# Four graph layers on one core: the first layer's mixing product in three fp32r passes, with the first edge work moved behind the second norm

### What is the reference?

```python
h = jnp.maximum(_layernorm(x, axis=-1), 0.0)
# first layer, adj = (marked edges + eye) / row sums
h = h @ W + b
out = diffusion_weights[0] * h
cur = h
for i in range(3):
    cur = adj @ cur
    out = out + diffusion_weights[i + 1] * cur
x = x + relu(out)
# second layer: attention over edges, 8 heads, on relu(norm(x))
# third layer: mean over neighbours and two projections, normed over nodes
# fourth layer: agg = segment_sum(h[dst] * edge_weight, src); x + agg @ weight.T
```

### Which lines change?

The mixing product is split in high and low fp32r parts: ScalarE casts `hwb` and `poly2` to their high parts, VectorE subtracts for the low parts, and TensorE runs three passes instead of one fp32 product. The parts lie in tiles that are free then (`xT_part`, `cube_part`). VectorE's two products for the first edge parts (`scaled_part(1, 0, 4)` and `high_part(0)`) go from before the mixing's end to behind the second norm; the three edge tiles between the score vectors go behind the transposes, so that five stand there; ScalarE's `low_tiles` are cut into other pieces. Semaphore increments that nothing waited for are dropped.

```diff
+        hwb_part = [part[:].rearrange("p k n -> p (k n)").rearrange("p (t d) -> p t d", t=NT) for part in xT_part]
+        poly2_part = cube_part
...
# ScalarE
-            low_tiles(2, 7)
+            low_tiles(2, 3)
+            act.wait_ge(S["hwb_ok"], 1)
+            nc.scalar.copy(hwb_part[0][:, 0, :], hwb[:, 0, :]).then_inc(S["hwb_hi"], 1)
+            act.wait_ge(S["prod1_pe"], 1)
+            for t in range(NT):
+                act.wait_ge(S["poly2_ok"], t + 1)
+                nc.scalar.copy(poly2_part[0][:, t, :], poly2[:, t, :]).then_inc(S["poly2_hi"], 1)
+            low_tiles(3, 4)
+            act.wait_ge(S["hwb_ok"], 2)
+            nc.scalar.copy(hwb_part[0][:, 1, :], hwb[:, 1, :]).then_inc(S["hwb_hi"], 1)
...
-            low_tiles(7, 8)
+            low_tiles(4, 6)
             act.wait_ge(S["tuT_pe"], 1)
             nc.scalar.copy(tuT[:], bank[3][0:SW, 0:N]).then_inc(S["tuT_ok"], 1)
+            low_tiles(6, 8)
...
# VectorE
-            dve.wait_ge(S["ew_ok"], 1)
-            scaled_part(1, 0, 4)
+            for t in range(NT):
+                dve.wait_ge(S["poly2_hi"], t + 1)
+                nc.vector.tensor_tensor(poly2_part[1][:, t, :], poly2[:, t, :], poly2_part[0][:, t, :].bitcast(F32), ALU.subtract
+                                        ).then_inc(S["poly2_lo"], 1)
             dve.wait_ge(S["hw_pe"], 2)
             nc.vector.scalar_tensor_tensor(out=hwb[:, 1, :], in0=bank[7][:], scalar=rs[:, 0, 1:2], in1=b0_b, op0=ALU.mult, op1=ALU.add
                                            ).then_inc(S["hwb_ok"], 1)
-            high_part(0)
+            for t in range(NT):
+                dve.wait_ge(S["hwb_hi"], t + 1)
+                nc.vector.tensor_tensor(hwb_part[1][:, t, :], hwb[:, t, :], hwb_part[0][:, t, :].bitcast(F32), ALU.subtract).then_inc(S["hwb_lo"], 1)
...
             layernorm_dve(1, relu=False)
+            dve.wait_ge(S["ew_ok"], 1)
+            scaled_part(1, 0, 4)
+            high_part(0)
             dve.wait_ge(S["v_pe"], 1)
...
# TensorE
-            pe.wait_ge(S["poly2_ok"], NT)
+            for k, i in ((0, 0), (0, 1), (1, 0), (1, 1)):
+                pe.wait_ge(S["hwb_hi"], k + 1)
+                pe.wait_ge(S[("poly2_hi", "poly2_lo")[i]], NT)
+                for t in range(NT):
+                    nc.tensor.matmul(bank[MIX + t][:], poly2_part[i][:, k, t * P:(t + 1) * P], hwb_part[0][:, k, :],
+                                     start=(k + i == 0), stop=False)
+            pe.wait_ge(S["hwb_lo"], NT)
             for t in range(NT):
                 for k in range(NT):
-                    if t == 0:
-                        pe.wait_ge(S["hwb_ok"], k + 1)
-                    last = nc.tensor.matmul(bank[MIX + t][:], poly2[:, k, t * P:(t + 1) * P], hwb[:, k, :], start=(k == 0), stop=(k == NT - 1))
+                    last = nc.tensor.matmul(bank[MIX + t][:], poly2_part[0][:, k, t * P:(t + 1) * P], hwb_part[1][:, k, :],
+                                            start=False, stop=(k == NT - 1))
                 last.then_inc(S["mix_pe"], 1)
...
             for k in range(KT):
                 score_vectors(k, k + 1)
-                if k < 3:
-                    weigh_edges(k, k + 1)
...
             transpose_h(1, "h1T_pe")
             pe.wait_ge(S["rdeg_ok"], 1)
             row_of(bank[1], lambda t: rdeg[:, t:t + 1]).then_inc(S["rdegb_pe"], 1)
-            weigh_edges(3, 5)
+            weigh_edges(0, 5)
```

More of the change, by code:

```diff
@@ L204, in gnn_program @@
                      "ld_cols", "ld_a", "ld_wsT", "node1_ok", "node_ids", "eye_ok", "eyew_ok", "x2_beta", "pick_ok",
-                     "zero_ok", "ew_ok", "hot_ok", "srcw0_ok", "counted", "srcw1_ok", "srcw2_ok",
+                     "zero_ok", "ew_ok", "hot_ok", "srcw0_ok", "srcw1_ok", "srcw2_ok",
                      "counts_pe", "cnt_act", "cntT_pe", "cntT_ok", "d_ok", "dT_pe", "sym_ok", "dinv_ok", "rsum_ok", "y2s_ok", "dw3_hi", "dw3_lo", "cube_hi", "cube_lo", "linear_ok",
-                     "prod1_pe", "poly1_ok", "poly1_hi", "poly1_lo", "prod2_pe", "poly2_ok", "mask_ok", "rdeg_ok", "rdegb_pe", "cntmean_ok",
+                     "prod1_pe", "poly1_ok", "poly1_hi", "poly1_lo", "prod2_pe", "poly2_ok", "poly2_hi", "poly2_lo", "hwb_hi", "hwb_lo", "mask_ok", "rdeg_ok", "rdegb_pe", "cntmean_ok",
                      "h0T_pe", "hw_pe", "hwb_ok", "mix_pe", "mixrelu_ok", "sum0_ok", "nmean0_ok",
-                     "sq0_ok", "v_pe", "vb_pe", "vb_ok", "h0T_ok", "h1T_pe", "h1T_hi", "h1T_lo", "ws_hi", "ws_lo", "wr_hi", "wr_lo",
+                     "sq0_ok", "v_pe", "vb_ok", "h0T_ok", "h1T_pe", "h1T_hi", "h1T_lo", "ws_hi", "ws_lo", "wr_hi", "wr_lo",
                      "w3_hi", "w3_lo", "l2r_pe", "v_hi", "v_lo", "tu_pe", "tu_ok", "tuT_pe", "tuT_ok", "tuT_lo",
@@ L215, in gnn_program @@
                      "bnsd_ok", "y_ok", "yT_pe", "weighed_pe", "mat_hi", "mat_lo", "h_hi0", "h_hi1", "h_lo", "agg3_pe",
-                     "agg3_hi", "agg3_lo", "l3_pe", "x_ok", "warm_ok", "stored", "dve_own", "pool_own"):
+                     "agg3_hi", "agg3_lo", "l3_pe", "x_ok", "stored", "dve_own", "pool_own"):
             sem(name)
@@ L366, in _ @@
             act.wait_ge(S["zero_ok"], 1)
-            nc.scalar.activation(warm[:], eps_s[:], ACT.Sqrt).then_inc(S["warm_ok"], 1)
+            nc.scalar.activation(warm[:], eps_s[:], ACT.Sqrt)
             for t, name in enumerate(("ln0_h_act", "ln0_h_dve")):
@@ L413, in _ @@
             layernorm_act(1)
-            nc.scalar.activation(warm[:], eps_s[:], ACT.Exp).then_inc(S["warm_ok"], 1)
+            nc.scalar.activation(warm[:], eps_s[:], ACT.Exp)
             for j in range(2):
@@ L830, in count_edges @@
                                 last.then_inc(S["counts_pe"], 1)
-                            elif g == CHUNKS[c][1] - 1 and i == 1 and half == NT - 1:
-                                last.then_inc(S["counted"], 1)
             def weigh_edges(a, b):
```

### Where does the old version spend its time?

How to read it: one execution, slowest core, us unless ns; L and a number is a source line. 1 busy time by engine, 2 the same in 40 slices (tenths; PEclk the granted TensorE clock), 3 DMA queues, 4 the chain that set the end, 5 groups by cost and what they waited for, 6 DMA issues and landing times.

```text
span 109.9 us, 1989 instructions
## 1 busy us (share of the span) xinstructions
PE 100.5 (91%) x727; PEld 81.4 (74%) x727; DVE 80.4 (73%) x199; ACT 64.6 (59%) x141; POOL 43.6 (40%) x45
## 2 busy tenths in 40 slices
PE   5799999999999499897999999969999999989990
PEld 2276675463699387485999998969999998869890
DVE  3799989999382945999977998986454859953241
ACT  3769674497684701999999206958924577322200
POOL 6499300000009799900047940299930019700000
PEclk9999999999999999999999999999999999999999
DMA  2899999940000000000000000000000000000014
GB/s 58 291 342 423 364 393 403 406 160 3 3 0 0 0 6 0 0 0 0 0 0 6 0 0 0 0 6 0 0 3 0 6 0 3 0 0 0 6 46 145
DMA packets 5002, 8.44 MB, mean 77 GB/s; under 512 B 1152, under 2 KB 1408, under 8 KB 4992
## 3 DMA queue, kind: packets, MB, share of 16 engines
q1 hardware_dynamic: 4704, 7.79, 19.5%
q10 hardware_dynamic: 288, 0.52, 1.3%
HBM read 7.79 MB, written 0.52 MB: 76 GB/s over the span
## 4 chain that ended last, share of the span: by engine, by line
PE 58%; DVE 27%; ACT 7%; issue 4%; DMA 2%; DVEq 0%; ACTq 0%
PE bank L844 14%; PE bank L827 6%; PE bank L920 5%; PE bank L1059 5%; PE bank L1067 5%; PE bank L1092 5%; PE bank L876 3%; PE bank L954 3%; ACT w_l L436 2%; PE bank L865 2%; DMA edges_i<-in_edges 2%; PE bank L1027 2%; DVE dst_hot L539 2%; DVE src_hot L539 2%; DVE h_low L533 2%
## 5 line engine op out<-in xcount | busy, mean ns | idle before, releaser
L844 PE MATMUL bank<-src_w,dst_hot 128*128 128x256 bf16 x136 | 23.7, 275 | 0.0
L844 PE MATMUL bank<-src_hot,dst_hot 128*128 128x256 bf16 x68 | 18.7, 275 | 0.0
L290 POOL TENSOR_TENSOR src_w<-src_hot,ew_part 128x512 bf16<-128x512 bf16 x12 | 12.6, 1046 | 10.4 <-DVE h L519 9.0
L284 POOL TENSOR_TENSOR w_low<-w_l,w_high 128x512 fp32r<-128x512 f32 x8 | 11.2, 1404 | 11.7 <-ACT w_high L486 9.6
L844 PEld LDWEIGHTS bank<-src_w,dst_hot 128*128 128x128 bf16 x136 | 13.1, 97 | 2.1
L359 ACT ACTIVATE src_w<-src_hot,ew_lo 128x256 bf16<-128x256 bf16 x26 | 11.7, 568 | 0.0
L827 PEld LDWEIGHTS bank<-dst_hot,src_hot 128*128 128x128 bf16 x68 | 6.4, 98 | 4.3 <-DVE src_hot L539 2.5
L827 PE MATMUL bank<-dst_hot,src_hot 128*128 128x256 bf16 x68 | 8.8, 279 | 0.8 <-DVE src_hot L539 0.8
L428 ACT ACTIVATE w_l<-prod,tu 128x256 f32<-128x256 f32 x16 | 7.1, 495 | 2.1 <-DVE zmax L675 2.1
L314 POOL TENSOR_TENSOR wl_low<-w_l2l,wl_high 128x512 fp32r<-128x512 f32 x4 | 5.4, 1359 | 6.6 <-ACT wl_high L444 6.4
L865 PE MATMUL bank<-w_l,prod 128*128 128x512 f32 x16 | 8.0, 591 | 0.0
(11 more groups left out here) (203 smaller groups left out, 249.6 us busy)
## 6 DMA issues: line engine op xcount, KB each, us to landing
w_l<-in_w SPq DMA_DIRECT2D x1, 1024.0 KB, 7.8
w_l<-in_ws SPq DMA_DIRECT2D x1, 1024.0 KB, 9.8
probs<-in_ws_T SPq DMA_DIRECT2D x1, 1024.0 KB, 12.0
w_l2l<-in_wl_T SPq DMA_DIRECT2D x1, 1024.0 KB, 12.3
w_l<-in_w_T SPq DMA_DIRECT2D x1, 1024.0 KB, 13.7
w_l<-in_wr_T SPq DMA_DIRECT2D x1, 1024.0 KB, 7.1
rows_s<-in_rows SPq DMA_DIRECT2D x1, 794.0 KB, 11.3
x<-in_x ACTq DMA_DIRECT2D x2, 256.0 KB, 3.2
```

The source lines that it names most:

```text
L284: nc.gpsimd.tensor_tensor(w_part[1][:, k], raw[:, k], w_part[0][:, k].bitcast(F32), ALU.subtract).then_inc(S[low_ok], 1)
L290: last = nc.gpsimd.tensor_tensor(src_w[i][:, g], src_hot[:, g], ew_part[:, i, 2 * g:2 * g + 2].unsqueeze(1).broadcast_to([P, N, 2]), ALU.mult)
L844: last = nc.tensor.matmul(halves(2)[:, half, :], dst_hot[:, e // 2, half * P:(half + 1) * P, e % 2], src_w[part][:, e // 2, :, e % 2], sta ...
```

### How fast was the old version?

| | before |
|---|---|
| median of 3 runs | 111.69 us (111.6 to 113.08) |
| the profiled execution | 111.67 us, span 109.9 us |
| TensorE matmuls, busy | 100.5 us (91%) |
| VectorE, busy | 80.4 us (73%) |
| ScalarE, busy | 64.6 us (59%) |
| GpSimd, busy | 43.6 us (40%) |
| TensorE on the chain that ended last | 58% |
| VectorE on it | 27% |
| granted clock of TensorE, mean | 1.0 of full speed |

### Did it help?

Change in run time: +3.2%.

| | before | after |
|---|---|---|
| median of 4 runs | 111.75 us (111.6 to 113.08) | 115.73 us (115.28 to 117.23) |
| ratio to before | | 1.032 (95% interval 1.021 to 1.043) |
| the profiled execution | 111.67 us, span 109.9 us | 117.23 us, span 115.5 us |
| TensorE matmuls, busy | 100.5 us | 104.9 us |
| VectorE, busy | 80.4 us | 83.6 us |

The change made the kernel slower by 3.2%.

A forecast was written before the change was run, and what follows sets the result against it. The prediction took the path through the second norm, VectorE's edge products, rdeg and the tiles behind it as bounding: +0.15 +2.04 +0.3 = +2.5 us, 114.2; likeliest 114.3 us, range 112.6 to 117.0.

The forecast's parts named there:

- little was to be had at the mixing: Mixing before the second norm: passes wait for ScalarE's cast and VectorE's subtraction, ending at 28.9, the second half 0.2 us earlier.
- The way in which the time could have ended on the other side: At mixing: cast and subtraction hidden, mixing ends 1 to 2 us earlier, repaying VectorE's moved work, 112.0 us; faster given 0.05.
- VectorE's products, put behind the norm, bring `rdeg` back to where it was: Behind the second norm: two edge products, 2.44 us, put v_high at 35.1 against 34.95, +0.15 us; chain to rdeg equally long.
- GpSimd was to stretch the products: VectorE's edge products behind the second norm: sharing with GpSimd may stretch them by some tenths, +0.3 us in the sum.
- three more tiles behind `rdeg` cost 2.04 us: On TensorE behind rdeg: five edge tiles follow instead of two, 2.04 us more on the path.
- The clock: TensorE's wait of about 4 us may lower its clock; five tiles cost up to 3 us more, 117; three in ten.

### Why was the prediction right in direction and in part of the mechanism, and where it fell short?

The main cause of the measured 3.2% is the new order of work behind the second norm. With the move of the edge work alone, and mixing left as it was, the kernel took 116.15 us, as slow as with the whole change (115.73); with three of the five tiles put in the gap ahead of the wait for `rdeg` (VectorE's reciprocal degrees, which the row of degrees on TensorE needs), and nothing else altered, it took 111.43. The kernel before took 111.75 us, and 111.93 where it was run again beside these two. Behind `rdeg`, where the order tells, 4.65 us were lost: 2.05 by three more tiles standing there, 2.60 by TensorE's clock, which fell while it waited.

- **That little was to be had at the mixing: right.** It was said that the passes wait for a cast and a subtraction, so that mixing ends only 0.2 us earlier. It ended 3.59 us behind the start of `hwb`'s second half, against 3.64 before, 0.05 us earlier. Of the two it was the cast that held it: eight matmuls began at 28.48, when it was done, and the subtraction, over at 29.15, was in time for the last four at 29.52. With the three passes but without the move the median of ten runs was 113.08 us, 1.0% above before, and in the trace the stretch from that start to the end was 84.33 us against 84.40: the passes bring no gain, and they don't make the loss. The way in which the time could have ended on the other side, both of them hidden, did not come about. One reading of the profile was wrong: that half of `hwb` did not start when its projection was done, but 0.24 us later, when VectorE had finished an edge product; with the product moved it starts 0.03 us behind. So the move gained some 0.2 us ahead of mixing, which the forecast did not have.
- **That VectorE's products, put behind the norm, bring `rdeg` back to where it was: right.** Forecast was 0.15 us later; from the start of that half of `hwb` it was 12.06 - 11.97 = 0.09 us. GpSimd was to stretch the products by 0.3 us; they took 1.22 and 1.23 us, against 1.22 before, so this term of the sum was nothing.
- **That three more tiles behind `rdeg` cost 2.04 us: right.** With TensorE kept busy by matmuls of zeros, so that the clock stayed up, the stretch from `rdeg` to the scores took 4.16 us against 2.11 before.
- **The clock: the step that failed.** Its fall was seen as possible, was given three chances in ten, and was left out of the likeliest sum. In the profile of the changed kernel it fell from 2.4 to 1.2 GHz while TensorE stood idle, and the five tiles took 5.50 us and the degree rows 1.22, where at full clock they took 3.40 and 0.71: 2.61 us, close to the 3 us set as its price. Every run of the changed kernel showed a mean granted clock of 0.955 or 0.97. The Trainium skill, "TensorE: Matmul & The Clock Gate", section "Part 1: The HAM clock gate", says that the lower level is the default and that it is activity that lifts it; the trace agrees, with 0.50 over the idle end of the gap and 1.00 again between 44 and 45 us, with the tiles running from 40.34. The profile of before gave a reason for more weight, though no proof: its own wait at that place, the longest of TensorE in it, was 1.6 us at full clock, and the forecast made it about 4.
- **What came back later was not in the sum.** From the first matmul of the scores to the end the changed kernel took 69.66 us, 0.66 less than before. With the move alone 0.36 came back, with the passes and ScalarE's new pieces alone 0.77. In the two traces with the old pieces an edge product of VectorE took 1.72 us on the chain of waits in the attention (58.87 to 60.59 before); in the four with the new ones it is not on the chain and took 1.22 us. No run changed the pieces alone, so that they are the cause is not shown.

In sum -0.05 at mixing, +0.14 up to `rdeg`, +4.65 behind it (2.05 order, 2.60 clock) and -0.66 later make +4.08 us, or some 3.9 with what was gained ahead of `hwb`; between the medians it is 3.98. The forecast was +2.5, with a range that had room for the clock. With the clock kept up the trace shows +1.42 us, so the terms that the forecast did add up came to about 1 us too much (the stretch by GpSimd, and what came back later), and that made up for part of the missing clock: so much of its closeness is luck.

### What carries over to other kernels?

Filler work of an engine is worth what its place is worth: before moving it, ask what that engine will do in the old place, and whether the new place is ahead of or behind the next wait on the chain. The same tiles cost nothing ahead of the wait for `rdeg` and 2 us behind it. And a gap that opens on TensorE can have a second price, the clock of what follows, which a chain of waits read at full clock does not show.

### What did the runs show of the hardware that was not expected?

The clock can fall without any idle time. In the run with three tiles in the gap TensorE was busy without a break from 27.85 us on, but from about 30 us with nothing except the score matmuls of 48 columns; its windows show the fall between 33 and 34 us.

```profile
32.00:33.00 1.00, 1.00 (x12) 1.00 (x11) 0.87 (x5) 0.78 (x5) 0.00 (x0) 1.00 0.00 0
33.00:34.00 1.00, 1.00 (x13) 0.91 (x12) 0.96 (x3) 0.98 (x2) 0.00 (x0) 0.63 0.00 0
34.00:35.00 1.00, 1.00 (x8) 0.84 (x6) 0.91 (x2) 1.00 (x1) 0.02 (x1) 0.50 0.00 0
```

It cost the transposes 0.88 us (1.97 against 1.09), which the wait for `rdeg` hid. The same narrow stretch went at 1.00 in the profile of the changed kernel, up to the idle gap, and in the one with zeros in the gap, so it doesn't lower the clock every time; what decides that is open here. But the mark of a busy engine in the profile is no sign that its clock will hold.

Where the clock did fall in the changed kernel, it fell behind such a stretch and 2.3 us or so of idle time (35.57 to shortly before 38). In the profile of the kernel with the three passes alone TensorE idled 1.93 us for `rdeg` at 1.00, behind a stretch with the edge tiles of 256 columns in it.
